# Image columns interleaved over even and odd partitions, and each slot of patches loaded as two fields of channel groups

### What does this kernel compute?

```python
x = x + _L0_conv_ref(_gn(x), L0_conv_weight, L0_conv_scale)   # sign(x) * sign(w), 3x3, times scale[c]
x = x + _L1_conv_ref(_gn(x), ...)

def _L1_conv_ref(x, ...):                    # K = 7, G = 16, C = 64, H = W = 56
    r = einsum('oc,bchw->bohw', w_r, x) + b_reduce          # 16 values per pixel
    r = relu((r - bn_mean) * scale + bn_beta)
    ker = einsum('oc,bchw->bohw', w_s, r) + b_span          # 49 taps x 16 groups per pixel
    for ki in range(K):
        for kj in range(K):
            out = out + xp[:, :, :, ki:ki + H, kj:kj + W] * ker[:, :, ki * K + kj][:, :, None]
    return out
```

### What was edited?

The column index of `xn` is rearranged: image columns 0 to 31 (with padding) go to even pairs and 32 to 63 to odd ones, so that after the transpose they lie on even and odd partitions; the near write is the even partitions, the far write the odd. The image's first column moves from 3 to 4. `parts`, `parts_dram` and a slot of `patches` hold two fields of eight channel groups each, one behind the other, and a slot is loaded in two transfers with semaphores of their own. Normalizations and the reduction of the second pair, which now cross from one column half to the other, are issued in two pieces. The warming matmuls ahead of the first unit go from 14 to 3.

```diff
+RUN = SLOT // 2
+LEFT = PAD + 1
+FIELD = PART // 2
-PATCHES = 16 * JX * len(ROW_SETS)
+PATCHES = 16 * JX
-NEAR_WRITE, DWRITE = 16 * 2 * TURNED, (16 * 2, 16 * 4)
+NEAR_WRITE, DWRITE = 16 * 2 * TURNED, (16 * 2, 16 * 8)
-WARM, WARM_MORE, WARM_FIRST, WARM_END = 40, 9, 14, 3
+WARM, WARM_MORE, WARM_FIRST, WARM_END = 40, 9, 3, 3
...
-        D = nc.dram_tensor("parts_dram", (PAIRS, 128, LEVELS, PART), F16, kind="Internal").ap()
+        D = nc.dram_tensor("parts_dram", (PAIRS, 128, LEVELS, 2, FIELD), F16, kind="Internal").ap()
...
-        xn4 = xn[:].rearrange("p (cy x y) -> p cy x y", x=XW, y=2)
+        xn4 = xn[:].rearrange("p (cy x y a) -> p cy a x y", x=XW // 2, y=2, a=2)
+
+        def spans(width=W, left=LEFT, step=1):
+
+            half = XW // 2
+            first = min(width, max(0, -(-(half - left) // step)))
+            return [(a, left + step * i - half * a, i, n) for a, i, n in ((0, 0, first), (1, first, width - first)) if n]
...
-        Ev = parts[:].rearrange("m l (k n) -> m l k n", k=4)
+        Ev = parts[:].rearrange("m l (f k y n) -> m l k y f n", f=2, k=4, n=C)
...
-            def parts_out(p, k, many, done, first=0, last=128):
+            def parts_out(p, k, many, done, side):
                 sp.wait_ge(low_done, 4 * p + k + many)
-                at = slice(1024 * k, 1024 * (k + many))
-                sp.dma_start(D[p, first:last, 0:2, at], parts[first:last, :, at]).then_inc(done, 16)
+                at = slice(512 * k, 512 * (k + many))
+                fields = parts[side:128:2].rearrange("m l (f n) -> m (l f) n", f=2)
+                sp.dma_start(D[p, 64 * side:64 * side + 64, 0:2, :, at].rearrange("m l f n -> m (l f) n"), fields[:, :, at]).then_inc(done, 16)
...
-            def block_rows(p, jx, first, rows):
-                at = (p * 128 + 2 * PX * jx) * LEVELS * PART + first // 2 * PART
-                return bass.AP(tensor=D.tensor, offset=at, ap=[[PART, rows // 2], [128, 2], [1, SLOT]])
+            def block_rows(p, jx, field):
+                at = (p * 128 + 2 * (LEFT - PAD + PX * jx)) * LEVELS * PART + field * FIELD
+                return bass.AP(tensor=D.tensor, offset=at, ap=[[PART, 64], [C, 2], [1, RUN]])
...
-                for i in range(JX):
-                    for first, rows in ROW_SETS:
-                        sp.dma_start(X[first:first + rows, slot_of(e) + i, :], block_rows(e // E, JX * (e % E) + i, first, rows)
-                                     ).then_inc(patches_in[e % LOAD_SEMS], 16)
+                for field in range(2):
+                    for i in range(JX):
+                        sp.dma_start(X[:, slot_of(e) + i, RUN * field:RUN * (field + 1)],
+                                     block_rows(e // E, JX * (e % E) + i, field)).then_inc(patches_in[field][e % LOAD_SEMS], 16)
...
                 rows = turned(p).rearrange("p (k y) w -> p k y w", y=2)[:, :, y]
-                act.activation(xn4[:, 1 + y:1 + y + H // 2, PAD:PAD + W, 1 - y], rows, ACT.Identity,
-                               bias=col(S_NB), scale=col(S_RS)).then_inc(xn_ready, 1)
+                for a, at, i, n in spans():
+                    act.activation(xn4[:, 1 + y:1 + y + H // 2, a, at:at + n, 1 - y], rows[:, :, i:i + n], ACT.Identity,
+                                   bias=col(S_NB), scale=col(S_RS)).then_inc(xn_ready, 1)
...
                     for px in range(PX):
-                        rhs = xn4[:, cy:cy + JY, PAD + px:PAD + px + W - PX + 1:PX, yp]
-                        mm = pe.matmul(bank("red", 1, 0)[32 * px:32 * px + 32, dy, 0:JN],
-                                       wboth[:].rearrange("p h b o -> p (h b o)"),
-                                       rhs.rearrange("p y x -> p x y"), start=True, stop=True)
+                        for a, at, i, n in spans(W // PX, LEFT + px, PX):
+                            rhs = xn4[:, cy:cy + JY, a, at:at + PX * n - PX + 1:PX, yp]
+                            mm = pe.matmul(bank("red", 1, 0)[32 * px:32 * px + 32, dy, JY * i:JY * (i + n)],
+                                           wboth[:].rearrange("p h b o -> p (h b o)"),
+                                           rhs.rearrange("p y x -> p x y"), start=True, stop=True)
...
-                at = slice(128 * AHEAD * stack, 128 * (AHEAD * stack + JY))
-                return X[0:ROWS, slot_of(e):slot_of(e) + JX, at].rearrange("k s (y g n) -> k g s y n", g=GROUPS, n=8)[:, g]
+                start = RUN * (g // 2 % 2) + C * AHEAD * stack
+                return X[0:ROWS, slot_of(e):slot_of(e) + JX, start:start + C * JY].rearrange(
+                    "k s (y g n) -> k g s y n", g=GROUPS // 2, n=8)[:, 2 * (g // 4) + g % 2]
...
-                if n % GP == 0:
-                    pe.wait_ge(*loaded(e))
+                if n % (GP // 2) == 0:
+                    pe.wait_ge(*loaded(e, n % GP // (GP // 2)))
```

More of the change, by code:

```diff
@@ L66 @@
 ROWS = (K - 1 + PX) * 2 * LEVELS * 2
-ROW_SETS = ((0, 128),)
 SLOT = (JY + AHEAD) * 128
+RUN = SLOT // 2
 CY, XW = 32, 64
@@ L99 @@
 TURNED = 4
-NEAR, NEAR_STEPS = 64, 3
-NEAR_WRITE, DWRITE = 16 * 2 * TURNED, (16 * 2, 16 * 4)
+NEAR_STEPS = 3
+NEAR_WRITE, DWRITE = 16 * 2 * TURNED, (16 * 2, 16 * 8)
 ACT_SELECTS = POS // 2 - 1
@@ L263, in build @@
         wboth_ready = sem("wboth_ready")
-        patches_in = [sem(f"patches_in{i}") for i in range(LOAD_SEMS)]
+        patches_in = [[sem(f"patches_in{f}_{i}") for i in range(LOAD_SEMS)] for f in range(2)]
         y_ready = sem("y_ready")
@@ L297, in read_by, with loaded @@
                     "turned": (out_added, out_count(2, 0) + 2 * (p + 1))}[kind]
-        def loaded(e):
-            return patches_in[e % LOAD_SEMS], patches_landed(e)
+        def loaded(e, field):
+            return patches_in[field][e % LOAD_SEMS], patches_landed(e)
         def patches_landed(e):
@@ L336, in halves_of @@
             rows = turned(p).rearrange("p (k y) w -> p k y w", y=2)[:, first:last, y, :]
-            return xn4[:, first + 1 + y:last + 1 + y, PAD:PAD + W, 1 - y], rows
+            return [(xn4[:, first + 1 + y:last + 1 + y, a, at:at + n, 1 - y], rows[:, :, i:i + n]) for a, at, i, n in spans()]
         def conv_rows(p, first, last):
@@ L482, in load_patches @@
                 if e >= LOAD_SEMS:
-                    sp.wait_ge(*loaded(e - LOAD_SEMS))
+                    sp.wait_ge(*loaded(e - LOAD_SEMS, 0))
+                    sp.wait_ge(*loaded(e - LOAD_SEMS, 1))
                 if e < NEAR_STEPS:
@@ L514, in _ @@
             for k in range(4):
-                parts_out(0, k, 1, d_near, 0, NEAR)
+                parts_out(0, k, 1, d_near, 0)
             load_patches(0)
@@ L530, in _ @@
                     if e == 0:
-                        parts_out(0, 0, 4, d_written[0], NEAR)
+                        parts_out(0, 0, 4, d_written[0], 1)
                     if p + 1 < PAIRS:
                         if s == 2:
-                            parts_out(p + 1, 0, 2, d_written[p + 1])
+                            for side in range(2):
+                                parts_out(p + 1, 0, 2, d_written[p + 1], side)
                         if s == 3:
-                            parts_out(p + 1, 2, 2, d_written[p + 1])
+                            for side in range(2):
+                                parts_out(p + 1, 2, 2, d_written[p + 1], side)
                             read_reduced()
@@ L575, in zeros @@
                 pool.memset(wboth[:].rearrange("p a b c -> p (a b c)").bitcast(U32), 0).then_inc(zeroed, 1)
[L576 to L579, removed]
+                pool.memset(xn[:, 0:2 * COLS], 0.0).then_inc(zeroed, 1)
+                pool.memset(xn[:, (H + PAD) // 2 * COLS:CY * COLS], 0.0).then_inc(zeroed, 1)
+                pool.memset(xn4[:, 2:(H + PAD) // 2, 0, 0:LEFT], 0.0).then_inc(zeroed, 1)
+                pool.memset(xn4[:, 2:(H + PAD) // 2, 1, LEFT + W - XW // 2:XW // 2], 0.0).then_inc(zeroed, 1)
                 pool.wait_ge(zeroed, ZEROS)
@@ L631, in _ @@
                 pool.wait_ge(affine_ready, 1)
-                to, rows = halves_of(0, k, y)
-                pool.tensor_scalar(to, rows, col(S_RS), col(S_NB), ALU.mult, ALU.add).then_inc(xn_ready_pool, 1)
+                for to, rows in halves_of(0, k, y):
+                    pool.tensor_scalar(to, rows, col(S_RS), col(S_NB), ALU.mult, ALU.add).then_inc(xn_ready_pool, 1)
             for u in range(UNITS * PAIRS - 1):
@@ L694, in normalize_first @@
                 act.wait_ge(affine_ready, 1)
-                to, rows = halves_of(0, k, y)
-                act.activation(to, rows, ACT.Identity, bias=col(S_NB), scale=col(S_RS)).then_inc(xn_ready, 1)
+                for to, rows in halves_of(0, k, y):
+                    act.activation(to, rows, ACT.Identity, bias=col(S_NB), scale=col(S_RS)).then_inc(xn_ready, 1)
             def normalize(p, y):
@@ L712, in high, with high_out @@
                     act.wait_ge(d_written[p - 1], DWRITE[p - 1])
```

(38 more changed lines are left out.)

### What does the profiler show before the change?

The page is one execution under the profiler, slowest core; times in us unless marked ns, Lnnn a source line. Parts: engine busy times, 40 slices in busy tenths (PEclk is TensorE's granted clock), DMA queues, the critical chain, the costliest instruction groups (busy, mean ns, idle before and its releaser), DMA issues.

```text
span 219.9 us, 5145 instructions; the slowest of 8 cores (216.4 to 219.9 us)
## 1 busy us (share of the span) xinstructions
PE 207.9 (95%) x2124; PEld 104.3 (47%) x2124; DVE 179.4 (82%) x232; ACT 59.8 (27%) x74; POOL 139.6 (63%) x162
## 2 busy tenths in 40 slices
PE   7979999999689979999999999999999989999993
PEld 3435557663334514555454544445444445355452
DVE  2489989955399946999989989998999899999963
ACT  3145666356000934122001053100105210151011
POOL 7037034000099964777799999999999976696730
PEclk9999999999999999999999999999999999999999
DMA  5994183948998599999995999999999833160403
GB/s 100 250 312 109 28 189 70 242 96 272 327 306 340 153 303 279 342 245 234 376 343 180 302 286 363 278 336 305 317 331 301 204 85 45 41 256 3 167 0 128
DMA packets 14056, 48.62 MB, mean 221 GB/s; under 512 B 1710, under 2 KB 7007, under 8 KB 13855
## 3 DMA queue, kind: packets, MB, share of 16 engines
q1 hardware_dynamic: 8768, 41.14, 59.6%
q10 hardware_dynamic: 5264, 7.15, 13.1%
HBM read 34.66 MB, written 12.43 MB: 214 GB/s over the span
## 4 chain that ended last, share of the span: by engine, by line
POOL 44%; PE 20%; DMA 11%; issue 9%; DVE 9%; ACT 2%; SPq 1%; ACTq 1%; POOLq 0%; DVEq 0%
POOL folded L641 44%; DVE prod L1326 6%; PE ybank L872 6%; PE ybank L985 5%; DMA patches<-parts_dram 5%; DMA xs<-x_dram 4%; DMA parts_dram<-parts 3%; PE obank L1016 3%; ACT parts L713 2%; PE obank L872 2%; PE obank L1000 1%; PE ybank L1040 1%; PE ybank L1065 1%; DVE rowsums L1205 1%; ACTq L719 1%
## 5 line engine op out<-in xcount | busy, mean ns | idle before, releaser
L641 POOL TENSOR_TENSOR folded<-prod 128x448 f32<-128x448 f32 x111 | 125.5, 1140 | 49.7 <-DVE prod L1326 46.3
L1326 DVE TENSOR_TENSOR prod<-ybank,relu 128x896 f32<-128x896 f32 x112 | 121.3, 1091 | 18.8 <-PE ybank L985 8.9
L985 PE MATMUL ybank<-patches,wspan 120*64 120x448 f16 x896 | 92.8, 355 | 3.2 <-DMA patches<-parts_dram 2.0
L985 PEld LDWEIGHTS ybank<-patches,wspan 120*64 120x64 f16 x896 | 46.5, 109 | 51.8 <-DVE prod L1326 19.4
L767 ACT ACTIVATE osb<-obank,alpha 128x448 f32<-128x448 f32 x13 | 8.2, 633 | 89.5 <-PE obank L1016 89.5
L1016 PE MATMUL obank<-folded,esum 128*32 128x448 f32 x222 | 24.1, 545 | 0.0
L1000 PE MATMUL obank<-patches,wbias 120*32 120x448 f16 x448 | 23.8, 354 | 0.0
L1000 PEld LDWEIGHTS obank<-patches,wbias 120*32 120x32 f16 x448 | 10.7, 96 | 11.5 <-issue 4.6
L1024 PE MATMUL obank<-wbias 128*128 128x448 f16 x52 | 12.6, 406 | 1.3 <-POOL wbias L565 1.3
L872 PE MATMUL ybank<-signs,convw 128*128 128x448 bf16 x63 | 12.2, 354 | 0.5 <-ACT signs L684 0.5
L713 ACT ACTIVATE parts<-ybank 128x1024 f16<-128x1024 f32 x8 | 8.2, 1023 | 15.3 <-PE ybank L937 14.2
(11 more groups left out here) (128 smaller groups left out, 147.5 us busy)
## 6 DMA issues: line engine op xcount, KB each, us to landing
patches<-parts_dram SPq DMA_DIRECT2D x28, 960.0 KB, 14.2
parts_dram<-parts SPq DMA_DIRECT2D x3, 1024.0 KB, 14.5
sums_dram<-osb ACTq DMA_DIRECT2D x11, 224.0 KB, 9.2
signs<-sums_dram ACTq DMA_DIRECT2D x11, 224.0 KB, 13.4
out_dram<-xs SPq DMA_DIRECT2D x2, 896.0 KB, 3.7
parts_dram<-parts ACTq DMA_DIRECT2D x3, 512.0 KB, 9.6
blocks<-signs SPq DMA_DIRECT2D x4, 290.0 KB, 4.7
parts_dram<-parts SPq DMA_DIRECT2D x4, 256.0 KB, 4.1
```

The costliest lines, as they stand in the source:

```text
L641: pool.tensor_tensor(folded[:, u % FOLDED, :], prod[:, u % 2, 0, :], prod[:, u % 2, 1, :], ALU.add).then_inc(fold_done, 1)
L985: mm = pe.matmul(bank("unit", p, n)[64 * t:64 * t + 64, h, 0:N], wspan[0:ROWS, stack, 2 * gp + t, h, :], of_group(e, stack, 2 * gp + t), s ...
L1326: dve.tensor_tensor(prod[:, u % 2].rearrange("m h (n c) -> m h n c", c=GC), bank("unit", p, n)[:, :, 0:N].rearrange("m h (n c) -> m h n c" ...
```

### How fast was the old version?

| what | value |
|---|---|
| time, median of 3 runs | 221.47 us (220.94 to 221.88) |
| the profiled execution's own time | 221.69 us |
| its span, slowest core (all cores) | 219.9 us (216.4 to 219.9) |
| busy: TensorE matmuls / VectorE / GpSimd / ScalarE | 207.9 / 179.4 / 139.6 / 59.8 us |
| product on VectorE (L1326) | 112 of 1.09 us |
| fold on GpSimd (L641) | 111 of 1.14 us |
| loads of patches | 28 of 960 KB, 14.2 us from issue to landing (median) |
| granted TensorE clock, mean of each core | 0.992 to 1.000 |

### What did the forecast say?

The prediction took a chain of transfers to bound the kernel where the change acts. It summed 221.5 - 3.5 (earlier first product) + 0.8 (added instructions) = 218.8 us and predicted 218.9 us, range 217.2 to 221.5.

### Faster or slower?

New time over old: 1.0395, so slower.

With the change the kernel takes 229.99 us (median of 4 runs, 229.85 to 231.52); the kernel before, on the same chip, 221.68 us. The ratio is 1.0395, with a 95% interval from 1.0364 to 1.0425: slower by 8 to 9 us, on the other side of the forecast and outside its range. Times are medians of all runs of a kernel, while ratios and intervals leave out its slow runs, so a ratio can differ a little from the quotient of two medians.

A forecast was written before the change was run, and what follows sets the result against it.

The forecast's parts named there:

- The chain of the start: At the start: waits from the first pair's last split through near write and first patch loads to the first unit.
- The first fields: First step's loads: 0.98 MB in about 4 us, landing near 52.5 to 54; first product at about 55.5, 3.5 us saved.
- The near write over all partitions: Near write at the start: may pass 210 GB/s, but runs halved to 1 KB; nothing counted for it.
- Twice the instructions in the second pair's normalization and reduction: Second pair's normalization (6.67 us) and reduction (3.61 us), where TensorE and VectorE stand still: an estimated 0.8 us charged.
- The steady stretch: Products and folds after the start: work kept, later loads issued well ahead; no cost counted.
- The strongest way to the other side: At the start, halved runs delay first fields; with added instructions about 222.5 us; slower by over 0.5% given 0.12.

### Why was the prediction wrong?

**The main cause.** Cutting each load of patches into two fields makes two transfers of one and halves its runs in DRAM from 7,680 to 3,840 bytes, and the same bytes then hold the DMA engines longer: with the loads alone cut in two in the kernel before, everything else untouched, the kernel took 230.44 us for 221.84, the whole loss of the change (229.99 for 221.68). A single run lasts 291 ns at the median and 149 ns halved, which is nearly even; but the means are 380 and, in that kernel, 211 ns, so two halves take 422 ns for 380, 11% more (13% in the changed kernel, with a mean of 215 ns). Added up over packets and divided by the 16 engines, the loads of the first pair's seven steps took 43.1 us before, 47.4 us with the loads alone cut in two and 48.8 us after the change.

The second pair's parts, which share the queues with these loads, were all in DRAM at 118.4 us before, at 125.1 us with the loads alone cut in two and at 129.4 us after the change (medians of the cores). The loads of the second pair's first step (step 7, counted from 0) wait for them, and the slack was only a few microseconds: on the slowest core of the kernel before these loads were there at 131.2 us, and TensorE took them up at 134.0. After the change TensorE stood still for 4.8 us there and 1.9 us at the step before, on the slowest core, and ran at a granted clock of 0.66 on average over the 6.5 us behind the longer wait.

Not all of this is the length of the runs. Twice the transfers with whole runs, on even and then odd partitions, took 45.7 us, added up in this way, and put the parts in DRAM at 122.4 us, still early enough to cost no time. Halving the runs added the rest and brought the landing past the slack.

The Trainium skill says under "Why small descriptors are slow (HBM only)", in "DMA: Bandwidth & Descriptors", that each packet has a fixed overhead of about three cycles inside a DMA engine. The medians agree with a small fixed cost (two times 149 ns against 291, 2.4%). The 11 to 13% in the means is more than that: the mean lies 89 ns over the median for a whole run and 62 to 66 ns for a half.

**Point by point.**

- *The chain of the start bounds the kernel where the change acts.* Right for the start. The change acts on every load of all 14 steps, though, and the end was set by another place, the border between the pairs.
- *The first fields would land at 52.5 to 54 us, and the first product start at about 55.5, 3.5 us earlier.* The mechanism was right and the size was off: the first fields were there at 55.7 us, 9.4 us after their issue and not 4, and the first product started at 56.88, 2.2 us earlier; over all cores it was 0.7 us (56.9 for 57.6 on average). Of the 2.2 us only 1.1 are the fields' (9.4 us from issue to landing for 10.6); the rest is the near write's. The sum had counted the bytes of the first fields alone at 253 GB/s; from their first issue to their landing all transfers together moved 142 GB/s, and ten more loads were issued behind the first two in that time.
- *The near write over all partitions gains nothing to be counted on.* A small miss: it landed 1.1 us earlier (45.67 for 46.73, on the slowest core). Its last piece took 4.66 us for 6.16, but was issued 0.4 us later. This was half of what the start gained, so that the 2.2 us came nearer to the forecast 3.5 by luck.
- *Twice the instructions in the second pair's normalization and reduction cost 0.8 us.* Too much: the normalization took 7.30 us for 6.67, the reduction 2.86 for 3.61, and the eight products around them (the 17th to the 25th) took 16.3 us for 16.4, median of the cores. With the interleaved columns alone, which have both, the kernel took 222.10 us for 221.84, and the traces show 0.4 us lost in another place, between the 33rd and the 41st product.
- *The steady stretch keeps its work, and later loads are issued well ahead.* **This is the step that failed.** The prediction put the price of finer loads at nothing once the start was over. But the loads of the second pair's first step wait for writes that stand between loads on the same queues, and were issued at 130.2 us where they had been issued at 118.8; before the change TensorE took them up at 134.0, 2.8 us after they were there. Step 6 of the first pair had its loads issued ahead (from 97.7 us) and still kept TensorE waiting for 1.9 us at 124.5. That the second pair's parts came in time before was a matter of a few microseconds: parts in DRAM 4.0 us later cost nothing (222.69 us for 222.72, with twice the transfers in whole runs), 6.7 us later, with halved runs, they cost the full 8.6 us.
- *The strongest way to the other side: halved runs slow the loads, so that the first fields land no earlier; 222.5 us.* The right suspect, looked for in the wrong place. It was priced at the start, where with the loads alone cut in two, and a step still waiting for all of them, the first product came 1.4 us later (59.0 us for 57.6, mean of the cores), and not at the border between the pairs, where the backlog of transfers ends in a wait.

**What else was ruled out.** With only the second pair's writes cut into eight transfers of half the runs the kernel took 222.27 us for 221.84. Twice the load transfers with whole runs, on alternate partitions, took 222.69 for 222.72. With the runs halved in steps 3 to 6 alone it took 230.91 us for 222.72, so the loads around the second pair's writes are enough.

**What stays open.** The packet times do not account for all of the lateness: with the loads alone cut in two they rose by 4.3 us for each engine, and the second pair's parts were in DRAM 6.7 us later; after the change it was 5.7 and 11.0 us. With halved loads alone the parts were in DRAM at 125.1 us, with the change at 129.4. The other 4 us go with the writes cut finer among halved loads, which wasn't tried apart: on the slowest core two pairs of writes held SyncE for 6.1 and 7.9 us, and the last was issued 5.1 us later than before. Writes of half the runs among whole loads put the parts in DRAM 1.4 us later. These 4 us didn't show in the time, perhaps because the fields let a step begin on half its slot. Why the mean of a halved run lies nearly as far over its median as that of a whole one isn't shown. Nor do the traces tell the 16 engines apart: before the parts were all in DRAM the DMA share fell to 0.33 (kernel after, 124 to 130 us), so the engines were no longer full while the last writes were still under way. In these windows the DMA share and GB/s are the last two columns.

```profile
112.00:118.00 6.00, 6.00 (x66) 2.76 (x64) 5.32 (x6) 0.64 (x1) 5.66 (x6) 1.00 1.01 324
118.00:124.00 6.00, 4.55 (x62) 2.01 (x58) 5.41 (x5) 0.00 (x0) 5.50 (x6) 1.00 0.90 246
124.00:130.00 6.00, 5.53 (x40) 2.60 (x40) 3.18 (x3) 0.00 (x0) 3.32 (x4) 0.72 0.33 126
```

### What carries over to other kernels?

When a change cuts transfers finer, price every transfer of its kind, not only the one it is meant to speed up: where the DMA engines are full for a long stretch, look for the next wait behind that stretch (here a write that gates the next phase's loads) and measure how much slack it has. No wait in the trace means only that the slack is above zero; a landing that is 4 us late can be free and one that is 6.7 us late cost 8.6 us. If only the first step gains from halves, splitting only its load is the thing to try; no run here did.

### What was not expected of the hardware?

- A write from alternate partitions is much quicker than one from a block of 64. Runs of 2,048 bytes written from partitions 0 to 63 (the near write before the change) took 139 ns on average; from the even partitions 101 ns, and halved to 1,024 bytes 48 ns. Reading whole slots into partitions 0 to 63 and 64 to 127 apart made a run take 527 ns (median) for 291, and the kernel 245.5 us; into even and odd partitions it stayed at 291. The Trainium skill, "SBUF — State Buffer", section "Door 1: The DMA port swizzle", says that partitions 0 to 63 reach only 8 of the 16 ports; these runs agree.
- The engine that issues can be held as well: among the cut loads, two writes took SyncE 6.11 us to issue, 5.42 of them for the second, where one of the same total size took 0.40 us before the change. The same bytes in two writes with as many runs among whole loads took 1.10 us.
- After 4.76 us of waiting, TensorE's granted clock averaged 0.66 over the next 6.5 us, between its levels of 1.2 GHz (0.50) and 2.4 GHz (1.00). After the wait of 1.93 us ahead of the first pair's last step it fell too (0.62 from 124 to 126 us, 0.53 from 126 to 128), while in the kernel before TensorE had waited 2.03 us ahead of the first unit and the clock stayed at 1.00. So the length of the wait alone did not decide it.
